# Four layers of graph network in one software pipeline: another order of the steps in the first and the last five iterations

## The diff under test

In the first and the last five iterations an engine no longer goes through the table's order. For each stream it has a queue of that stream's steps, in the order in which the iterations brought them, and a string of letters says from which queue the next step comes. Within one stream on one engine the order is as before; between streams it is the string's. Waits, signals, buffers, the loop and its order, and what each step does are the same. All streams' queues are empty at the end of a string, so the loop begins and ends with the same steps done.

```diff
--- before.py
+++ after.py
@@ -145,6 +145,29 @@
 }
 
 
+FILL = {
+    PE: ("aaaaaaaaaaaaaaaaaaaaaaaaaaaaaaaaaaaaaaaabaabaaababaaaaaabaaaabaaaababbabcaacbacacabaccaaaccaaaaacaaa"
+         "abacaaabccaacbcaaabacbacabaccacaccaaaccaaacab"),
+    DVE: ("aaaaaaaaaaaaaaaaaaaaaaaaaaaaaaaaaaaabaaabbbaaaabaaaabaaabaaababaacbacacbcbcaaccaaaacabacaaacaabacacb"
+         "aaccaacccbbccacacaaaccaaccabaacaccaacb"),
+    SCALAR: ("aaaaaaaaaaaaaaaaaaaaaaaaaaaaaaaaaaaaaaaaaabaabaaabaaabaaaaabaaabaaababaaabbcaaacabaacaccbaacaaaacaaa"
+         "aacaabaaaccbaabacacaccabaccabccacbcaaaaccaaa"),
+    POOL: ("aaaaaaaaaaaaaaaaaaaaaabbaabaaaaababaaacbacaaaabcaaaaaacbccabaaaa"),
+    SYNC: ("aaaaaaaaaaaaaaaaaaa"),
+}
+
+DRAIN = {
+    PE: ("acacbccccdcacbacdccdbccdbdbcdbcabcccccccbcaccccbaccccdacbccddcbcbdbdccdcbccbcccbccbcccccccbdccdccbdb"
+         "ccdbcdcdccccccccccccccdcccdccdccdcdcdcccccccdddddd"),
+    DVE: ("ccbccccabccadcccdbcacbdccccbcdbccdcccbacccccbcccccbccccbcdcdbccbcdaccccbccdbcdccbcbccccbccccccbccdcc"
+         "bcdbccdcccccbccdcdcccccccccccccccdccdccccdccccccdcccdccccddddd"),
+    SCALAR: ("cbccaccbaccaacacddccbdbcadcbcdccabcccabcbccccbcdaccccccabcdccdcbdbbcdaccdcccbccbbccbcccccbcccdccddbc"
+         "cbcdbcdccdcccccbccccccccccdccddcccdcdccdcccccccccddddddd"),
+    POOL: ("acbccabccdbacdbcdaaccbcbcdaccbdcbdcbccbccdcbdcdcccccdcdcdcddd"),
+    SYNC: ("aaaadddddad"),
+}
+
+
 def order(engine):
 
 
@@ -353,17 +376,20 @@
 
         def run(eng, engine, steps, end=G):
 
-            def iteration(i, whole):
+            def merged(letters, iterations):
+
+                queues = {s: iter([(i - delay, what, k) for i in iterations for delay, stream, what, k in ORDERS[engine]
+                                   if stream == s and 0 <= i - delay < G]) for s in "abcd"}
+                for stream in letters:
+                    g, what, k = next(queues[stream])
+                    steps[stream, what](g, k)
+                assert all(next(queue, None) is None for queue in queues.values())
+
+            merged(FILL[engine], range(BEHIND))
+            with eng.Fori(BEHIND, end) as i:
                 for delay, stream, what, k in ORDERS[engine]:
-                    if whole or 0 <= i - delay < G:
-                        steps[stream, what](i - delay, k)
-
-            for i in range(BEHIND):
-                iteration(i, False)
-            with eng.Fori(BEHIND, end) as i:
-                iteration(i, True)
-            for i in range(end, G + BEHIND):
-                iteration(i, False)
+                    steps[stream, what](i - delay, k)
+            merged(DRAIN[engine], range(end, G + BEHIND))
 
         rows = lambda w: w.rearrange("(c p) o -> p c o", p=P)
         wide = lambda v: v.partition_broadcast(P)
```

## The computation

```python
# x: (32, 256, 256) float32, adj: (256, 256) int32
def _L0_gnn_ref(h, adj, Wq, bq, Wk, bk, Wv, bv, Wo, bo):      # 8 heads of attention
    ...
    scores = jnp.where(mask, -jnp.inf, jnp.einsum('bhqd,bhkd->bhqk', q, k) * scale)
    out = jnp.einsum('bhqk,bhkd->bhqd', jax.nn.softmax(scores, axis=-1), v)
    ...
    return out @ Wo.T + bo
def _L1_gnn_ref(x, adj, W, b):                                 # mean over neighbours
    ...
    return deg[None, :, None] * (mi + b) + jnp.einsum('ij,bjo->bio', a, mj)
def _L2_gnn_ref(x, adj, W, a_src, a_dst):                      # one head of graph attention
    ...
    return jnp.einsum('bnm,bmd->bnd', attn, Wh)
def _L3_gnn_ref(enc_inputs, adj, W_heads, a_heads, W_out, a_out, w1, b1, w2, b2, ln_gamma, ln_beta):
    h = jax.nn.elu(_gat_heads(enc_inputs, adj, W_heads, a_heads))            # 4 heads
    h = jnp.transpose(h, (0, 2, 1, 3)).reshape(B, N, -1)
    out = jax.nn.elu(_gat_heads(h, adj, W_out[None], a_out[None])[:, 0])     # 1 head
    y = jnp.maximum(out @ w1 + b1, 0.0) @ w2 + b2 + out
    ...
x = _layernorm(x + _L0_gnn_ref(x, adj, ...), axis=-1)
x = _layernorm(x + _L1_gnn_ref(x, adj, ...), axis=-1)
x = _layernorm(x + _L2_gnn_ref(x, adj, ...), axis=-1)
x = _layernorm(x + _L3_gnn_ref(x, adj, ...), axis=-1)
```

## Where the time went without the edit

| what | before |
|---|---|
| median of 3 runs | 1801.17 us (1797.14 to 1805.2) |
| profiled execution, its own time | 1799.53 us |
| its span | 1797.7 us |
| PE busy | 1661.5 us (92%) |
| PEld busy | 1470.9 us (82%) |
| DVE busy | 1432.6 us (80%) |
| ACT busy | 1376.3 us (77%) |
| POOL busy | 1054.2 us (59%) |

### Profiler output for the unedited kernel

How to read it: one execution, slowest core, us unless ns; L and a number is a source line. 1 busy time by engine, 2 the same in 40 slices (tenths; PEclk the granted TensorE clock), 3 DMA queues, 4 the chain that set the end, 5 groups by cost and what they waited for, 6 DMA issues and landing times.

```text
span 1797.7 us, 41647 instructions
## 1 busy us (share of the span) xinstructions
PE 1661.5 (92%) x11536; PEld 1470.9 (82%) x11536; DVE 1432.6 (80%) x4934; ACT 1376.3 (77%) x3664; POOL 1054.2 (59%) x1967
## 2 busy tenths in 40 slices
PE   4567999999999999999999999999999999998884
PEld 3455798888888898888888898888888898887763
DVE  3454788888888888888888888888888888887763
ACT  3545788888888888888888888888888888886652
POOL 1344566666766666666766666666666666664432
PEclk7778999999999999999999999999999999999997
DMA  6311111211111112222111112221111112100000
GB/s 184 77 47 47 37 50 51 53 53 53 45 39 39 39 47 53 53 53 53 44 39 39 41 47 53 53 53 53 42 39 41 41 47 53 47 12 7 7 7 12
DMA packets 70345, 82.98 MB, mean 46 GB/s; under 512 B 14880, under 2 KB 45216, under 8 KB 70304
## 3 DMA queue, kind: packets, MB, share of 16 engines
q1 hardware_dynamic: 69728, 81.72, 17.3%
q10 hardware_dynamic: 576, 0.79, 0.2%
HBM read 23.73 MB, written 8.39 MB: 18 GB/s over the span
## 4 chain that ended last, share of the span: by engine, by line
PE 63%; POOL 12%; DVE 11%; issue 8%; ACT 3%; SPq 1%; DMA 0%; POOLq 0%; DVEq 0%; ACTq 0%
PE bk_cm L565 9%; PE bk_as L486 8%; PE bk_cm L486 7%; PE bk_h L680 5%; PE bk_d L477 4%; POOL a_p L1326 4%; PE bk_b L477 4%; PE bk_at L546 4%; PE bk_at L470 3%; PE bk_ct L470 3%; PE bk_at L477 3%; POOL norm_rstd L1285 3%; DVE a_s L1079 3%; PE bk_b L565 2%; POOL c_res L1364 2%
## 5 line engine op out<-in xcount | busy, mean ns | idle before, releaser
L1326 POOL TENSOR_SCALAR a_p<-a_p,a_inv 128x256 f32<-128x256 f32 x512 | 280.5, 562 | 77.7 <-DVE a_inv L1093 77.7
L796 ACT ACTIVATE a_p<-a_s,a_max 128x256 f32<-128x256 f32 x512 | 253.7, 499 | 26.3 <-PE bk_at L470 14.2
L1079 DVE CUSTOM_DVE_ANT_0 a_s<-bk_as,neg 128x256 f32<-128x256 f32 x512 | 196.1, 420 | 81.0 <-PE bk_as L526 68.4
L1326 POOL TENSOR_SCALAR c_s<-c_s,c_inv 128x256 f32<-128x256 f32 x256 | 121.2, 487 | 183.4 <-DVE c_inv L1188 183.4
L768 ACT ACTIVATE a_pT<-bk_at 128x512 f32<-128x512 f32 x256 | 151.0, 590 | 64.3 <-PE bk_at L470 64.2
L1336 POOL TENSOR_SCALAR c_nf<-neg,c_f 128x256 f32<-128x256 f32 x256 | 119.7, 485 | 137.2 <-DVE c_f L1172 137.2
L470 PE MATMUL bk_at<-ident,a_p 128*128 128x128 f32 x1024 | 159.5, 279 | 16.8 <-ACT a_pT L768 14.5
L1283 POOL TENSOR_TENSOR norm_ve<-norm_mv,eps 128x2 f32<-128x2 f32 x160 | 59.7, 373 | 170.8 <-DVE norm_mv L1058 170.7
L486 PE MATMUL bk_cm<-c_pT_h,wh_h 128*128 128x256 f32 x512 | 155.8, 304 | 3.1 <-DVE c_el L1198 2.9
L526 PE MATMUL bk_as<-a_ks,a_qs 96*128 96x256 f32 x512 | 126.2, 329 | 34.2 <-issue 16.5
L680 PE MATMUL bk_h<-w_h,c_hT_h 128*128 128x258 f32 x512 | 148.1, 289 | 2.2 <-DVE c_hT_l L1203 2.2
(11 more groups left out here) (225 smaller groups left out, 5908.2 us busy)
## 6 DMA issues: line engine op xcount, KB each, us to landing
a_qs<-a_qh SPq DMA_DIRECT2D x256, 64.0 KB, 2.0
a_ks<-a_kh SPq DMA_DIRECT2D x248, 64.0 KB, 2.0
a_xT<-in_xT_dram SPq DMA_DIRECT2D x32, 256.0 KB, 3.1
a_res<-in_x_dram SPq DMA_DIRECT2D x32, 256.0 KB, 2.8
a_qs<-a_ql SPq DMA_DIRECT2D x128, 64.0 KB, 2.0
out_dram<-c_out SPq DMA_DIRECT2D x32, 256.0 KB, 2.2
a_ks<-a_kl SPq DMA_DIRECT2D x124, 64.0 KB, 2.0
a_ks<-a_kh ACTq DMA_DIRECT2D x8, 64.0 KB, 2.0
```

The costliest lines, as they stand in the source:

```text
L796: last = act.activation(a_p[:, h % 2, m, :], a_s[:, h % 2, m, :], ACT.Exp, bias=a_max[:, h % 2, m:m + 1], scale=-1.0, accum_out=a_sum[:, h ...
L1079: last = dve.tensor_tensor_reduce(a_s[:, h % 2, m, :], bk_as[:, m, :], neg[:, m, :], -SCALE, HUGE, ALU.add, ALU.min, a_max[:, h % 2, m:m + 1])
L1326: last = pool.tensor_scalar(p[:, m, :], p[:, m, :], inv[:, m:m + 1], 1.0, ALU.mult, ALU.mult)
```

## A guess before measuring

The prediction took the first and last stretches to be bound by chains between engines and by engines waiting for input, not by amount of work. 1801 - 13 (beginning) - 15 (end) = 1773 us, 8 times in 10 between 1750 and 1796 us.

## Timing with the edit

Run time went down by 1.2%.

The changed kernel takes 1780.55 us (1778.96 to 1781.59) against 1801.84 us, a ratio of 0.9883 (0.9859 to 0.9907): 21 us less. The predicted 1773 us was 7.5 us too low; the range held the time.

A forecast was written before the change was run, and what follows sets the result against it.

The forecast's parts named there:

- The loop has nothing to give: In the loop, which the change does not touch: TensorE is busy for 99.02 of 100 us, so no gain there.
- At the beginning, b starts up to 27 us earlier and 13 us are won: First five iterations: b, and c behind it, start up to 27 us earlier, a's waits fill sooner; 13 us won.
- Stream a's own chain still paces these iterations: First five iterations: stream a's chain was to set their pace as before; no size of its own given.
- At the end, 15 of 21.9 idle us are won, because c is the longest remainder and gets runs of its own: Last iterations, three windows with 21.9 us idle: c's own runs, with b and d between, were to win 15 us.
- The last graph's d stays a chain that nothing overlaps: At the very end: d of the last graph was to stay without overlap; no gain counted.
- A string that puts a step before its input is there makes all streams behind it stand: Rival, on several engines: a further 10.8 us stall, nothing won elsewhere, 1812 us; slower by over 0.5% had chance 0.08.

## Looking back

### Why the prediction was right or wrong

The time fell by 21 us, 1801.84 to 1780.55 us, where 28 us were forecast as 13 at the beginning and 15 at the end. The main cause of what was measured is the beginning: with the strings of the first five iterations alone the kernel took 1787.57 us, 13 us less. The strings of the last five alone gave 1794.80 us, 5.7 us less.

- *The loop has nothing to give.* It held: TensorE is busy for 99.04 of 100 us inside the loop after the change, 99.02 before, and the lead of 11.9 us at the first output is 12.6 us at the loop's last one.
- *At the beginning, b starts up to 27 us earlier and 13 us are won.* The size held: b's first transposition runs at 90.5 and not 112.2 us, 21.8 us earlier, and the first output is 11.9 us earlier. The reason was only half of it. When the first three iterations kept the loop's order, so that b started late, and the string's order came only behind them, the kernel took 1799.82 us, as without the change: the end kept its gain, and the beginning lost as much (first output at 276.9 us). When the string's order was kept up to the fourth graph's first projection and the loop's order taken behind it, 1788.89 us were measured: about half of the 13 us stayed by the medians. It takes both: b of the first graph in the third iteration, and an order behind it that lets c of the first graph follow at 138 and not at 168 us.
- *Stream a's own chain still paces these iterations.* It didn't in the fourth and fifth: a's graphs came 47.5 us apart before the change and 40 us after it, with the same a. What held them was the order of the three streams: with the early b but the loop's order behind it they came 47 us apart again, and with the late b but the string's order behind it 40 us. In the changed kernel TensorE is busy for 9.2 us more between 90 and 210 us.
- *At the end, 15 of 21.9 idle us are won, because c is the longest remainder and gets runs of its own.* This is the step that failed, by size: 5.3 us in the traces. TensorE's idle time from the loop's last output to the last instruction went from 46.2 us (213.9 us less 167.7 busy) to 39.7 us (208.6 less 168.9), and 1.3 us of that was taken back by slower matmuls. Idle time in a window was counted as if a new order could have most of it. But up to c of the last graph, 131 us, TensorE is 88 and 90% busy, and from b of the third-last graph to b of the last it took 91.6 us before and 91.4 us after. Leaving out most of d's matmuls in the four older graphs (9.1 us of TensorE's busy time) gave 1 to 3 us; cutting some 12 us out of b's own chain let c of the last graph start only 3.4 us earlier. What c waits for in the trace is a buffer: in the last three graphs b's result was ready 5.7 to 6.9 us before it could be written as c's input, because that input and the copy of it that d adds at its end (`c_res`) have one buffer each: the copy of the graph before must be made first, and that waits until d of the graph two ahead has read its own. So c and d of one graph fill the time of two graphs (86.4 of 87.9 us). That this sets the pace is read from the trace; no run with a second buffer shows what it costs.
- *The last graph's d stays a chain that nothing overlaps.* It held: from its first matmul to the start of the last normalisation 28.9 us before (1765.23 to 1794.09) and 28.4 us after (1747.73 to 1776.15).
- *A string that puts a step before its input is there makes all streams behind it stand.* Not in this change, but it is what the kernel with the late start of b ran into: TensorE waited 6.5 us for b's input, and the first output came at 276.9 us, 7 us later than with the loop's order throughout the beginning. The page "TensorE: Matmul & The Clock Gate" of the Trainium skill, section "Architectural detail: the array is 16× 32×32, not 1× 128×128", says that ScalarE and VectorE take their instructions strictly first in, first out, and that TensorE may draw weight loads ahead of matmuls. The trace agrees so far that no matmul of another stream filled those 6.5 us.

### What to carry to other kernels

In a pipeline whose loop is full, the unrolled iterations ahead of it and behind it can still be worth over 1%: there, order work that waits on nothing else into the time in which only one stream exists, and order what follows from it too, since a head start that the later order doesn't use is worth half or less. Measure such a change with marks that mean the same step in both traces (first output, last output of the loop, last output), not with windows at the same time. Idle time is no forecast of what an order can win: look first at what paces from one graph to the next, down to which buffer a step waits to have free. And an order fitted to one start time can lose more than it wins when that start is moved (5 us here).

### What the runs showed of the hardware

The beginning differs from execution to execution by as much as a small change is worth. With the same order in the first five iterations, the first output came at 267.2 us in the kernel before and at 269.9 us with the end's strings alone; and at 252.2, 254.8, 255.3 and 255.7 us in the four kernels with the beginning's strings. Between 50 and 90 us the granted clock of the first two was 0.74 and 0.63. So 3 us at the first output can't be read as an effect; the 12 us can.

TensorE's two levels show in the last graph's d, which has TensorE mostly waiting (busy for 13.2 of 32 us): in the changed kernel eight matmuls of 128x256 take 3.78 us there, at a granted clock of 0.50, and 1.89 us in d of the third-last graph, at 1.00. The page "TensorE: Matmul & The Clock Gate" of the Trainium skill, section "Part 1: The HAM clock gate (the "warmup" mystery)", says that the lower level, 1.2 GHz, is the resting state and that work lifts it to 2.4 GHz; the trace agrees with the two durations beside it, a ratio of 2.0. How many matmuls a stretch has doesn't settle its level: between 100 and 125 us the changed kernel has 80 matmul instructions for 65 and a granted clock of 0.66 for 0.79, between 90 and 130 us 175 for 136 and 0.78 for 0.74.
